# Turning the attention probabilities with a transposing DMA instead of TensorE

### Which function is being tuned?

```python
q = _rms_norm((x @ Wq.T)...); k = _rms_norm((x @ Wk.T)...); v = (x @ Wv.T)...   # 16 heads, 4 key heads, 128 wide
q = q * cos + _rotate_half(q) * sin;  k = k * cos + _rotate_half(k) * sin
scores = jnp.einsum('bhgtd,bhkd->bhgtk', qg, k) * Dh ** -0.5
mask = (dist >= 0) & (dist <= WINDOW)
att = softmax(where(mask, scores, min))
ctx = jnp.einsum('bhgtk,bhkd->bhgtd', att, v)
x = x + (ctx @ Wo.T) * silu(ffn(xn))
```

### What does the change do?

GpSimd's multiplication now writes the high half of the probabilities as float16 rows. VectorE makes the low half from the rows: four operations of 128x128 that multiply the exponential by the reciprocal and subtract the high half. One DMA a unit, issued from SyncE, turns both halves (128 rows of 1024 float16) into pT. TensorE's transposes, ScalarE's copy and VectorE's split from PSUM are gone. The low half comes five steps after the projection and the product with v stays at seven; pr, prow, pT and m2 have two buffers, and the waits follow.

```diff
-PROJ, TURN, SCORE, TURNP, CTX, OUTP, GATE = 0, 2, 3, 6, 7, 8, 8
+PROJ, TURN, SCORE, PLOW, CTX, OUTP, GATE = 0, 2, 3, 5, 7, 8, 8
...
-        m2 = sbuf(ctx, nc, "m2", [P, HKV, QW], F32)
+        m2 = sbuf(ctx, nc, "m2", [P, 2, QW], F32)
...
-        pr = sbuf(ctx, nc, "pr", [P, HKV, 4, P], F32)
-        pT = sbuf(ctx, nc, "pT", [P, 2, 512], F16)
+        pr = sbuf(ctx, nc, "pr", [P, 2, 4, P], F32)
+        prow = sbuf(ctx, nc, "prow", [P, 2, 2, 512], F16)
+        pT = sbuf(ctx, nc, "pT", [P, 2, 2, 512], F16)
...
-                        e.wait_ge(p_lo, u.n + 1)
+                        e.wait_ge(p_turn[u.par], turned(u))
...
-                        for i in range(4):
-                            mm = e.transpose(turnp_b[:, i * P:(i + 1) * P], pr[:, u.g, i, :], k.ident[:, :])
-                        mm.then_inc(p_turn, 1)
...
-                        if not (t.first and l < TURNP):
-                            e.wait_ge(p_lo, j * UNITS + (l - TURNP + 1))
+                        if not (isinstance(t.tile, int) and t.tile == 0):
+                            e.wait_ge(k_lo, t.tile)
...
-                        nc.scalar.activation(pT[:, HI, :], turnp_b[:, :], ACT.Copy).then_inc(p_hi, 1)
...
-                        nc.vector.tensor_tensor(pT[:, LO, :], turnp_b[:, :], pT[:, HI, :], ALU.subtract).then_inc(p_lo, 1)
+                    u = unit(j, l, PLOW, part)
+                    if u:
+
+                        v.wait_ge(normed, u.n + 1)
+                        for i in range(4):
+                            low = nc.vector.scalar_tensor_tensor(prow[:, u.par, LO, i * P:(i + 1) * P], pr[:, u.par, i, :], rden[:, u.g, i:i + 1],
+                                                                 prow[:, u.par, HI, i * P:(i + 1) * P], ALU.mult, ALU.subtract)
+                        low.then_inc(p_lo, 1)
...
+                        if not (isinstance(u.n, int) and u.n < 2):
+
+                            v.wait_ge(q_chain, u.n * 2 - 3)
+                        rotate(m1[:, u.g], m2[:, u.par], proj_b[1 if u.g == 2 else 0], 0, u.j).then_inc(q_rot, 1)
...
+                def turn(j, lu):
+
+                    u = Unit(j, lu // HKV, lu % HKV, lu % 2)
+                    sp.wait_ge(p_lo, u.n + 1)
+                    if u.n >= 2:
+                        sp.wait_ge(ctx_done, u.n - 1)
+                    sp.dma_start(pT[:, u.par].rearrange("p s (i c) -> p (s i) c", c=P), prow[:, u.par].rearrange("p s c -> p (s c)"),
+                                 transpose=True).then_inc(p_turn[u.par], 16)
...
-                        nc.gpsimd.tensor_tensor(pr[:, u.g], pr[:, u.g], rden[:, u.g].unsqueeze(2).broadcast_to([P, 4, P]),
-                                                ALU.mult).then_inc(normed, 1)
+                        if not (isinstance(u.n, int) and u.n < 2):
+
+                            p.wait_ge(p_turn[u.par], turned(u) - 16)
+                        nc.gpsimd.tensor_tensor(prow[:, u.par, HI].rearrange("p (i c) -> p i c", c=P), pr[:, u.par],
+                                                rden[:, u.g].unsqueeze(2).broadcast_to([P, 4, P]), ALU.mult).then_inc(normed, 1)
```

More of the change, by code:

```diff
@@ L63, in __init__ @@
         self.n = j * (B * HKV) + (b * HKV + g)
+        self.m = (b * HKV + g) // 2
 class Tile:
@@ L549, in attention_block @@
             sem(s) for s in ("q_turn", "k_turn", "q_hi", "k_hi", "v_hi", "q_lo", "k_lo", "v_lo", "k_own", "v_own"))
-        scored, maxed, exped, recip, normed, p_turn, p_hi, p_lo = (
-            sem(s) for s in ("scored", "maxed", "exped", "recip", "normed", "p_turn", "p_hi", "p_lo"))
+        scored, maxed, exped, recip, normed, p_lo = (
+            sem(s) for s in ("scored", "maxed", "exped", "recip", "normed", "p_lo"))
+        p_turn = [sem(f"p_turn{i}") for i in range(2)]
         down_done, fo_done, g0_done, table_set = (sem(s) for s in ("down_done", "fo_done", "g0_done", "table_set"))
@@ L563, in unit, with turned @@
             return Unit(jj, lu // HKV, lu % HKV, lu % 2)
+        def turned(u):
+            return u.j * (UNITS // 2 * 16) + u.m * 16 + 16
         def own(j, l, rel, part):
@@ L614, in steps @@
                                 mm = e.matmul(ctx_b[:, w * 256:(w + 1) * 256], vv[u.b][w][:, vs, u.g * DH:(u.g + 1) * DH],
-                                              pT[:, xs, w * 256:(w + 1) * 256], start=(i == 0), stop=(i == 2))
+                                              pT[:, u.par, xs, w * 256:(w + 1) * 256], start=(i == 0), stop=(i == 2))
                         mm.then_inc(ctx_done, 1)
[L617 to L622, removed]
-                        for i in range(4):
-                            mm = e.transpose(turnp_b[:, i * P:(i + 1) * P], pr[:, u.g, i, :], k.ident[:, :])
-                        mm.then_inc(p_turn, 1)
                     u = unit(j, l, SCORE, part)
@@ L718, in steps @@
                         nc.scalar.activation(cT[:, HI], ctx_view, ACT.Copy).then_inc(c_hi, 1)
-                    u = unit(j, l, TURNP, part)
-                    if u:
-                        s.wait_ge(p_turn, u.n + 1)
-                        nc.scalar.activation(pT[:, HI, :], turnp_b[:, :], ACT.Copy).then_inc(p_hi, 1)
                     u = unit(j, l, TURN, part)
@@ L746, in steps @@
                         for i in range(4):
-                            ex = nc.scalar.activation(pr[:, u.g, i, :], score_b[:, i * P:(i + 1) * P], ACT.Exp,
+                            ex = nc.scalar.activation(pr[:, u.par, i, :], score_b[:, i * P:(i + 1) * P], ACT.Exp,
                                                       bias=nmax[:, u.g, i:i + 1], accum_out=den[:, u.g, i:i + 1])
@@ L800, in steps @@
                         nc.vector.tensor_tensor(cT[:, LO], ctx_view, cT[:, HI], ALU.subtract).then_inc(c_lo, 1)
-                    u = unit(j, l, TURNP, part)
+                    u = unit(j, l, PLOW, part)
                     if u:
-                        v.wait_ge(p_hi, u.n + 1)
-                        nc.vector.tensor_tensor(pT[:, LO, :], turnp_b[:, :], pT[:, HI, :], ALU.subtract).then_inc(p_lo, 1)
+                        v.wait_ge(normed, u.n + 1)
[3 more added lines that the diff above has]
+                        low.then_inc(p_lo, 1)
                     u = unit(j, l, SCORE, part)
@@ L836, in steps @@
                         nc.vector.tensor_scalar(ss[:, u.g], ss[:, u.g], DH * RMS_EPS, None, ALU.add)
-                        rotate(m1[:, u.g], m2[:, u.g], proj_b[1 if u.g == 2 else 0], 0, u.j).then_inc(q_rot, 1)
+                        if not (isinstance(u.n, int) and u.n < 2):
+                            v.wait_ge(q_chain, u.n * 2 - 3)
+                        rotate(m1[:, u.g], m2[:, u.par], proj_b[1 if u.g == 2 else 0], 0, u.j).then_inc(q_rot, 1)
                     u = unit(j, l, SCORE, part)
@@ L890, in _ @@
                 run(v, steps)
+            @block.sync
+            def _(sp):
+                def turn(j, lu):
[5 more added lines that the diff above has]
+                                 transpose=True).then_inc(p_turn[u.par], 16)
+                for j in range(TPB):
+                    for lu in range(UNITS):
+                        turn(j, lu)
             @block.gpsimd
@@ L916, in steps @@
                         p.wait_ge(q_rot, u.n + 1)
-                        normalise(m1[:, u.g], m2[:, u.g], ss[:, u.g], q_chain, u.n, q_ready)
+                        normalise(m1[:, u.g], m2[:, u.par], ss[:, u.g], q_chain, u.n, q_ready)
                     t = own(j, l, 0, part)
```

### What did one profiled run look like?

One profiled execution on the slowest core, in us unless ns is written; L12 is line 12 of the kernel. 1 busy time (PEld: TensorE's weight loads), 2 busy tenths in 40 slices (PEclk: granted clock), 3 DMA queues, 4 the chain that ended last, 5 costly groups with the idle time before them and its releaser, 6 DMA issues. The chain is left out here.

```text
span 675.7 us, 13165 instructions
## 1 busy us (share of the span) xinstructions
PE 590.0 (87%) x4376; PEld 402.9 (60%) x4376; DVE 577.8 (86%) x1060; ACT 415.5 (61%) x1547; POOL 461.6 (68%) x416
## 2 busy tenths in 40 slices
PE   3868999869999999999999999999998887888892
PEld 1345665546766766766766666666666645545561
DVE  5886544678999999999999999999998599999998
ACT  3424334567777777777776777777776374645451
POOL 2998101778887887887887887888876145575751
PEclk9999999899999999999999999999999999989797
DMA  8899600000000000000000000000000000000001
GB/s 295 179 164 132 85 0 1 1 0 2 1 1 0 0 0 0 0 0 0 0 0 0 0 0 0 0 0 0 0 0 1 1 8 1 1 13 18 20 12 63
DMA packets 9480, 16.94 MB, mean 25 GB/s; under 512 B 1264, under 2 KB 6640, under 8 KB 9328
## 3 DMA queue, kind: packets, MB, share of 16 engines
q0 software_dynamic: 2880, 8.39, 8.2%
q1 hardware_dynamic: 6576, 8.24, 3.6%
HBM read 22.92 MB, written 2.10 MB: 37 GB/s over the span
## 5 line engine op out<-in xcount | busy, mean ns | idle before, releaser
L911 POOL TENSOR_TENSOR pr<-pr,rden 128x512 f32<-128x512 f32 x64 | 66.6, 1041 | 69.6 <-DVE rden L842 69.6
L602 PE MATMUL outb<-wo,cT 128*128 128x256 f16 x768 | 94.5, 273 | 10.3 <-DVE cT L800 10.2
L747 ACT ACTIVATE pr<-score_k,nmax 128x128 f32<-128x128 f32 x256 | 91.5, 385 | 18.2 <-DVE nmax L810 18.2
L735 ACT ACTIVATE sq<-proj 128x128 bf16<-128x128 f32 x256 | 67.4, 278 | 45.1 <-PE proj L587 45.1
L587 PE MATMUL proj<-wq,xnT 128*128 128x512 f16 x384 | 94.6, 383 | 0.6 <-PEq L274 0.6
L602 PEld LDWEIGHTS outb<-wo,cT 128*128 128x128 f16 x768 | 73.8, 98 | 32.5 <-DVE cT L800 18.0
L900 POOL TENSOR_TENSOR m<-m 128x512 f32<-128x512 f32 x64 | 84.2, 1315 | 3.1 <-DVE m L789 3.1
L903 POOL TENSOR_TENSOR m<-m,ss 128x512 f32<-128x512 f32 x64 | 66.6, 1041 | 5.0
L901 POOL TENSOR_TENSOR ss<-ss,mhalf 128x4 f32<-128x4 f32 x64 | 67.7, 1058 | 0.0
L728 ACT ACTIVATE qT<-turn_q 128x512 f16<-128x512 f32 x64 | 39.1, 610 | 42.8 <-PE turn_q L651 42.8
L747 ACT ACTIVATION_READ_ACCUMULATOR pr<-score_k,nmax 128x1 f32 x256 | 57.3, 224 | 0.0
(11 more groups left out here) (162 smaller groups left out, 1446.3 us busy)
## 6 DMA issues: line engine op xcount, KB each, us to landing
x_sb<-in_x SPq DMA_DIRECT2D x4, 512.0 KB, 8.5
wq<-in_wq POOLq DMA_DIRECT2D x4, 512.0 KB, 8.1
wo<-in_wo POOLq DMA_DIRECT2D x4, 512.0 KB, 10.9
wf<-in_wf POOLq DMA_DIRECT2D x4, 512.0 KB, 14.0
x<-x_sb SPq DMA_DIRECT2D x3, 512.0 KB, 3.0
gu_raw<-in_wgu SPq DMA_DIRECT2D x2, 704.0 KB, 6.3
rope<-in_cos_sin SPq DMA_DIRECT2D x1, 1024.0 KB, 11.4
wkv<-in_wkv POOLq DMA_DIRECT2D x4, 256.0 KB, 4.9
```

The lines of the kernel that those rows point to most:

```text
L602: mm = e.matmul(out_b[u.b][:, 0:D], cT[:, cs, h].rearrange("p w q -> p (w q)"), k.wo[:, ws, u.g * G + h, :], start=(u.g == 0 and h == 0 an ...
L735: r = nc.scalar.activation(sq[:, u.par, h], bk[:, h * DH:(h + 1) * DH], ACT.Square, accum_out=ss[:, u.g, h:h + 1])
L747: ex = nc.scalar.activation(pr[:, u.g, i, :], score_b[:, i * P:(i + 1) * P], ACT.Exp, bias=nmax[:, u.g, i:i + 1], accum_out=den[:, u.g, i: ...
L911: nc.gpsimd.tensor_tensor(pr[:, u.g], pr[:, u.g], rden[:, u.g].unsqueeze(2).broadcast_to([P, 4, P]), ALU.mult).then_inc(normed, 1)
```

### What were the times without the change?

| | |
|---|---|
| median time | 678.65 us |
| profiled execution: time, span | 677.56 us, 675.7 us |
| busy share of the span: TensorE, VectorE, ScalarE, GpSimd | 87%, 86%, 61%, 68% |
| granted TensorE clock, mean | 0.985 |
| GpSimd L911, L900, L901, L903: mean of one | 1041, 1315, 1058, 1041 ns |
| VectorE L868, x_sb<-x_sb,pair, 128x256, 16 times: shortest, median | 424, 955 ns |
| VectorE L800 (context split), L842 (reciprocal) from 200 to 300 us: mean of one | 665, 162 ns |
| TensorE L624 (turning the probabilities) from 200 to 300 us: mean of one | 274 ns, four a unit |
| ScalarE L723 (copy of the high half) from 200 to 300 us: mean of one | 631 ns |
| load of 256 KB (wkv), issue to landing | 4.9 us |

### Faster or slower?

Change in run time: +11.0%.

After the change the kernel takes 754.79 us (median of 4 runs, 752.38 to 756.94), against 679.88 us for the kernel before on the same chip (4 runs, 677.7 to 683.29). The ratio is 1.1096, with a 95% interval from 1.1035 to 1.1157: it is 75 us slower.

A forecast was written before the change was run, and what follows sets the result against it. VectorE was taken as the limit: a step of about 9.0 us, some 2.75 us above the 6.25 us unit, times 64 units adds 176 us, giving about 850 us. The range was 705 to 905 us.

The forecast's parts named there:

- The main cause: VectorE, 92.7 of 100 us busy, was taken as the limit; four subtractions of 128x128 with two SBUF inputs join it.
- the four waits: On VectorE, the new subtractions wait for GpSimd's instructions about 0.45 + 1.31 + 1.06 + 1.04 us a unit, if engines alternate.
- GpSimd's burst of four operations: GpSimd's run of about 4.4 us a unit from VectorE's reciprocal; the new subtractions were to come in its middle.
- the engines take turns: VectorE and GpSimd each block the other for a whole instruction; alternating, the four subtractions take 5.1 us a unit.
- two different copies of v: VectorE's copy of v: 0.42 us with GpSimd idle, 1.00 us when meeting GpSimd's multiplication; read as whole-instruction blocking.
- The sum of the step: VectorE's step: subtractions 5.1, context's split 0.665, maximum 0.675, exponentials 4 x 0.61, reciprocal 0.16; about 9.0 us, 2.75 more.
- the milder case: VectorE keeps its turn through all four subtractions: a unit grows by only 0.8 us or so, time about 730 us.
- The work of the four operations: Four subtractions on VectorE at 0.3 us each, 1.2 us a unit before waiting, from an addition of twice the size.
- their relief is worth little: Transposes leave TensorE and a 0.63 us copy ScalarE; only if TensorE were the limit, about 658 us; faster 0.06.
- The price of the transposes: Four transposes taken off TensorE, put at 4 x 274 ns a unit, 1.1 us.
- right that it fits: The DMA moves 256 KB a unit; a plain load that size landed in 4.9 us, expected to fit its two steps.

### Why was the prediction right in direction and too high?

The prediction was slower, 850 us with a range of 705 to 905; 754.79 us lies in the range, but the rise is 75 us where some 170 were forecast.

**The main cause, as forecast, is VectorE.** The change replaced a split of 43.2 us by four operations a unit with two large inputs in SBUF, which hold VectorE for 151.3 us. About 79 us of that is waiting for GpSimd's wide operations: with the first operand read from PSUM instead, and all else kept, they took 71.2 us and the kernel 697.07 us. So 57.7 of the 75 us are that wait, and the other 17 fit the longer work (71.2 us for 43.2). The Trainium skill, "SBUF — State Buffer", section "Who interferes with whom", says that a VectorE instruction with two SBUF inputs contends with a GpSimd instruction that reads SBUF, and that one with at most one such input, outside certain fast modes, does not. The trace agrees, with 1359 ns at the longest for the first kind and 351 for the second.

**The step that failed: the four waits were put at 0.45 + 1.31 + 1.06 + 1.04 = 3.9 us a unit.** They measured 1.2 us (a mean of 649 ns less 341 of work, four times). The sum took GpSimd's burst of four operations as four blocks, met whole in every unit. In a unit that starts where the sum has it, 0.4 us into the burst (309.10), the four operations took 2.57 us where four without waits took 1.1 us: they waited for the first two GpSimd operations, as forecast, and then the last two ran beside the third. This third one, the power on 128x4, lasts 1.06 us and blocks little: in another unit four operations ran through in 1.29 us almost wholly beside it. When it was replaced by a wide operation of 1.08 us, one operation rose from 649 to 941 ns on average and the kernel took 833.78 us. The Trainium skill, "SBUF — State Buffer", section "SBUF: two separate sides", says that the pair of ports which the two engines share is held for the whole instruction by whoever starts first. That agrees with the wide operations here and not with this power, and the measurement decides. That the engines take turns where wide operations follow one another was right: four operations needed 3.73 us against three of those. The forecast took the blocking from two different copies of v of one shape (0.42 and 1.00 us), not from one copy in two places; the copy of the keys bears it out, with a median of 1143 ns before and of 303 after the change.

**The sum of the step left out work, which hid part of that miss.** It added the context's split, the four operations, the maximum, the exponentials and the reciprocal to 9.0 us and set that against 6.25 us, the measured time of a unit with all its work. With the measured 2.4 us for the four operations (151.3 over 64) in place of 5.1, the same sum is 6.3 us, next to no slowdown. A unit in the loop took 7.48 us (the output additions from 195.55 to 584.46 us, 52 units), against 6.29 before (186.50 to 513.68 us, 52 units): 1.2 us more, between the 2.75 of this sum and the 0.8 of the milder case (VectorE keeps its turn), which was given without its terms. VectorE's work for keys, values and the output is in no term of the sum; in that stretch after the change it was busy with it for 86.2 us, 1.7 us a unit. So waits that were put too high and work that was left out ran against each other, and that 850 us is no further off is luck; so in part is the nearness of the 833.78 us, where the four operations still waited only 2.4 us a unit.

**The work of the four operations was about right.** Four were put at 1.2 us. They measured 1.1 us with the first operand in PSUM (71.2 over 64): one took about 0.34 us, not 0.3, but each starts before the last has ended.

**Relief on VectorE was left out.** The four operations meet GpSimd's burst, and others meet less of it: the copy of the keys fell from 16.3 to 4.9 us in all, the addition on the sums of squares (128x4) from 24.4 to 20.4, and VectorE's idle time by 14.2 us (span less busy time, 97.9 to 83.7). The account closes: 151.3 - 43.2 - 11.4 - 4.0 - 14.2 = 78.5 us, beside a span that grew by 76.7.

**TensorE and ScalarE: that their relief is worth little is supported, not shown alone.** The transposes and the copy were busy 38.8 and 40.3 us before. With only one of the four operations left, VectorE has less to do than before the change, and the kernel still takes 678.89 us, no clear gain over 680.45; but GpSimd's waits for the DMA (36.3 us) are in that run too. The price of the transposes, 1.1 us a unit, was too high: they overlap, and 38.8 us over 64 units is 0.6 us.

**The DMA: right that it fits.** It was put at 4.9 us and lands in 3.0 us, and no product is seen to wait for pT. GpSimd's 84.3 us of waiting for it look like the cause and are not: with four buffers for the rows they fell to 21.3 us and the kernel took 765.83 us.

### What carries over to other kernels?

Before moving an elementwise operation to VectorE, count its SBUF inputs and look at what GpSimd does at that place in the step: here, two SBUF inputs beside a wide GpSimd operation meant up to one such operation of waiting (1359 ns for 341 of work), and four small operations paid it up to three times in a unit (3.73 us). Reading one operand from PSUM removed the wait (351 ns at most); the split that the change took away had been of that kind. When a step is added up, put in all the work of the engine that is the limit, also what is done only once in four units. A large wait on an engine that is not the limit is tested by taking its reason away, not believed.

### What was unexpected of the hardware?

GpSimd's power on 128x4 took as long as a multiplication on 128x512 (about 1.06 against 1.04 us) but did not keep VectorE out, while an addition of that length did (941 against 649 ns for one operation on average).

TensorE, less busy, did not keep its clock. Before the change the granted clock in the loop (186 to 513 us) was 1.00, its higher level of 2.4 GHz. After it, TensorE was busy for 0.64 of the 3.6 us from 236.0 to 239.6 us, and from 239.6 to 243.0 the granted clock was 0.50, the lower level of 1.2 GHz. Over the whole span the mean was 0.985 before, 0.968 after, and 0.911 with the wide operation in place of the power. The projection's product took 402 ns on average after, against 383 before. VectorE was busy for 96.8 of 100 us meanwhile, so this is not taken to have set the time; no run tests it.
